# Selective scan: the fourth block of turned states alternates between two ways of being summed

## The diff under test

Odd steps (the slot's number is odd): block 3 is weighed by ScalarE into a fourth part of the SBUF buffer, and TensorE's second sum is 512 instead of 256 columns wide. Even steps: block 3 stays with VectorE's running sum, except in the first step of each quarter, which also goes to ScalarE so that the wide sum starts the bank. VectorE adds after each odd step's scan. TensorE waits for the running sum only before it turns an odd state. At a quarter's end ScalarE copies 1024 instead of 768 columns, and the turning back adds both parts of block 3, by two more matmuls.

```diff
-        hc = sb("hc", [P, HC_DEEP, 3 * DI])
+        hc = sb("hc", [P, HC_DEEP, 4 * DI])
...
-        y_t = sb("y_t", [P, 3 * DI])
+        y_t = sb("y_t", [P, 4 * DI])
...
+        def on_vector(j, slot):
+
+            return slot % 2 == 0 and not (isinstance(j, int) and j == 0)
...
-                nc.scalar.activation(hc[:, slot, 2 * DI:3 * DI], turned_block(2), ACT.Identity,
-                                     scale=c_col(quarter, 2, j)).then_inc(upper_weighed, 1)
+                for i in (2,) if on_vector(j, slot) else (2, 3):
+                    ins = nc.scalar.activation(hc[:, slot, i * DI:(i + 1) * DI], turned_block(i), ACT.Identity,
+                                               scale=c_col(quarter, i, j))
+                ins.then_inc(upper_weighed, 1)
...
             def add_last(quarter, j, n):
 
-                quarter, j = before(quarter, j)
                 total = y_last[:, quarter % 2, :]
                 dve.wait_ge(upper_turned, n + 1)
                 dve.wait_ge(upper_weighed, n + 1)
-                if isinstance(j, int) and j == 0:
-                    ins = nc.vector.tensor_scalar(total, turned_block(3), c_col(quarter, 3, j), None, ALU.mult)
+                if isinstance(j, int) and j == 2:
+                    nc.vector.tensor_scalar(total, turned_block(3), c_col(quarter, 3, j), None, ALU.mult)\
+                        .then_inc(last_added, 3 if quarter == 0 else 4)
                 else:
-                    dve.wait_ge(last_added, n)
-                    ins = nc.vector.scalar_tensor_tensor(out=total, in0=turned_block(3), scalar=c_col(quarter, 3, j),
-                                                         in1=total, op0=ALU.mult, op1=ALU.add)
-                ins.then_inc(last_added, 1)
+                    dve.wait_ge(last_added, n - 1)
+                    nc.vector.scalar_tensor_tensor(out=total, in0=turned_block(3), scalar=c_col(quarter, 3, j),
+                                                   in1=total, op0=ALU.mult, op1=ALU.add).then_inc(last_added, 2)
...
-                if not (isinstance(n, int) and n == 0):
+                if slot == 1 and not (isinstance(j, int) and j == 1):
                     add_last(quarter, j - 1, n - 1)
...
-            def turn_state(n, slot):
+            def turn_state(n, slot, first=False):
 
                 pe.wait_ge(scanned, n + 1)
-                for blocks, free, done in (((2, 3), (upper_weighed, last_added), upper_turned),
-                                           ((0, 1), (lower_weighed,), lower_turned)):
-                    for sem_free in free:
-                        after(pe, sem_free, n)
+                for blocks, free, done in (((2, 3), upper_weighed, upper_turned), ((0, 1), lower_weighed, lower_turned)):
+                    after(pe, free, n)
+                    if done is upper_turned and slot % 2 == 1 and not first:
+                        pe.wait_ge(last_added, n)
...
-                nc.tensor.matmul(banks[:, y_bank + 1, 0:DI], ident[:], hc[:, slot, 2 * DI:3 * DI], start=start, stop=stop)\
-                    .then_inc(summed, 1)
+                width = 2 * DI if start or slot % 2 == 1 else DI
+                nc.tensor.matmul(banks[:, y_bank + 1, 0:width], ident[:], hc[:, slot, 2 * DI:2 * DI + width],
+                                 start=start, stop=stop).then_inc(summed, 1)
...
-                pe.wait_ge(last_added, (quarter + 1) * NS)
+                pe.wait_ge(last_added, (quarter + 1) * NS - 1)
+                for k in range(CT):
+                    nc.tensor.matmul(banks[:, y_bank + k, 3 * P:4 * P], y_last[:, quarter % 2, k * P:(k + 1) * P],
+                                     ident[:], start=False, stop=False)
```

More of the change, by code:

```diff
@@ L395, in copy_y @@
                 after(act, y_turned, quarter)
-                nc.scalar.activation(y_t[:], banks[:, y_bank:y_bank + 2, :].rearrange("p a n -> p (a n)")[:, 0:3 * DI],
+                nc.scalar.activation(y_t[:], banks[:, y_bank:y_bank + 2, :].rearrange("p a n -> p (a n)"),
                                      ACT.Copy).then_inc(yt_copied, 1)
@@ L544, in _ @@
                 steps(nc.vector, dve_step_of, quarter, 2, 6)
-            add_last(QUARTERS - 1, NS - 1, QUARTERS * NS - 1)
             gate_y(QUARTERS - 1)
@@ L635, in turn_y @@
                     nc.tensor.matmul(banks[:, y_bank + k, :], skip_diag[:, k, :], u[:, k, cols], start=True, stop=False)
-                pe.wait_ge(last_added, (quarter + 1) * NS)
+                pe.wait_ge(last_added, (quarter + 1) * NS - 1)
+                for k in range(CT):
+                    nc.tensor.matmul(banks[:, y_bank + k, 3 * P:4 * P], y_last[:, quarter % 2, k * P:(k + 1) * P],
+                                     ident[:], start=False, stop=False)
                 for i in range(BLOCKS):
                     for k in range(CT):
-                        src = y_last[:, quarter % 2, k * P:(k + 1) * P] if i == 3 else \
-                            y_t[:, i * DI + k * P:i * DI + (k + 1) * P]
-                        ins = nc.tensor.matmul(banks[:, y_bank + k, i * P:(i + 1) * P], src, ident[:],
+                        ins = nc.tensor.matmul(banks[:, y_bank + k, i * P:(i + 1) * P],
+                                               y_t[:, i * DI + k * P:i * DI + (k + 1) * P], ident[:],
                                                start=False, stop=(i == BLOCKS - 1))
@@ L664, in _ @@
                     add_up(n0 - 1, (n0 - 1) % HC_DEEP, stop=True)
-                turn_state(n0 + 1, 1)
+                turn_state(n0 + 1, 1, first=True)
                 if quarter > 0:
```

## What the kernel has to compute

```
def step(h, inputs):
    d_t, B_t, C_t, u_t = inputs
    dA = jnp.exp(d_t[:, :, None] * A)
    h = h * dA + (d_t * u_t)[:, :, None] * B_t[:, None, :]
    y_t = jnp.einsum('bdn,bn->bd', h, C_t)
    return (h, y_t)
...
_, ys = jax.lax.scan(step, h0, seq)
y = jnp.transpose(ys, (1, 0, 2)) + u * D
y = y * jax.nn.silu(z)
out = y @ W_out
return residual + out
```

## Baseline

| | |
|---|---|
| time, median of 3 runs | 1987.69 us (1985.85 to 1991.8) |
| the profiled execution: its own time | 1988.91 us |
| its span in the profile | 1987.1 us |
| mean granted TensorE clock | 0.938 |
| stretch 300 to 364 us: VectorE busy | 64.00 us |
| the same: GpSimd, ScalarE, TensorE busy | 58.66, 60.48, 58.61 us |
| the same: granted clock | 1.00 |
| L288, GpSimd product, x256 | mean 2363 ns |
| L374, ScalarE decay, x512 | mean 683 ns |
| L384 and L388, ScalarE weighing of one block, x768 | mean 464 and 468 ns |
| L502, VectorE running sum, x252 | mean 457 ns |
| L511, VectorE scan, x256 | mean 2276 ns |
| L625 and L626, TensorE sums, 512 and 256 columns, x512 each | mean 596 and 380 ns |

### Its profile

One profiled execution on the slowest core, in us unless ns is written; L12 is line 12 of the kernel. 1 busy time (PEld: TensorE's weight loads), 2 busy tenths in 40 slices (PEclk: granted clock), 3 DMA queues, 4 the chain that ended last, 5 costly groups with the idle time before them and its releaser, 6 DMA issues. The chain is left out here.

```text
span 1987.1 us, 34815 instructions
## 1 busy us (share of the span) xinstructions
PE 1702.3 (86%) x9248; PEld 1279.1 (64%) x9248; DVE 1405.1 (71%) x2527; ACT 1273.1 (64%) x3960; POOL 1099.7 (55%) x1108
## 2 busy tenths in 40 slices
PE   5699999989999997899999999888899499997824
PEld 2465565566556554588888888755688278886623
DVE  6899989999999997466666666724232566665377
ACT  4689989989998996377777777613122355555223
POOL 1289979988998995055555555704444343121014
PEclk9599999999999999999999999998899699999965
DMA  1123323333333333100000001003355200001000
GB/s 40 52 94 103 101 86 103 102 95 96 103 102 91 100 104 108 68 5 8 8 8 8 8 5 38 1 10 114 123 174 162 59 1 1 0 0 48 0 18 22
DMA packets 65605, 117.81 MB, mean 59 GB/s; under 512 B 9315, under 2 KB 25835, under 8 KB 65115
## 3 DMA queue, kind: packets, MB, share of 16 engines
q1 hardware_dynamic: 59896, 94.24, 15.7%
q0 software_dynamic: 5600, 22.30, 3.4%
HBM read 108.27 MB, written 11.15 MB: 60 GB/s over the span
## 5 line engine op out<-in xcount | busy, mean ns | idle before, releaser
L288 POOL TENSOR_TENSOR m_work<-m_du,m_b_rows 128x1024 f32<-128x1024 f32 x256 | 604.7, 2363 | 142.0 <-DVE m_work L511 70.3
L511 DVE TENSOR_TENSOR_SCAN m_work<-m_banks,m_work 128x1024 f32<-128x1024 f32 x256 | 582.6, 2276 | 3.2 <-ACT m_banks L374 2.8
L374 ACT ACTIVATE m_banks<-m_delta,m_a_neg 128x510 f32<-128x510 f32 x512 | 332.7, 683 | 33.0 <-DVE m_work L511 3.5
L616 PE MATMUL m_banks<-m_ident,m_work 128*128 128x128 f32 x2048 | 276.2, 279 | 72.3 <-DVE m_y_last L502 51.0
L616 PEld LDWEIGHTS m_banks<-m_ident,m_work 128*128 128x128 f32 x2048 | 224.3, 143 | 161.4 <-DVE m_work L511 112.0
L963 ACT ACTIVATE c_e_b<-c_banks,c_nmax 128x77 f32<-128x77 f32 (+2 forms) x768 | 242.8, 341 | 74.8 <-DVE c_nmax L1066 73.8
L625 PE MATMUL m_banks<-m_hc,m_ident 128*128 128x512 f32 x512 | 263.2, 596 | 0.4
L875 POOL TENSOR_TENSOR c_e_b<-c_e_b,c_z_inv 128x154 f32<-128x154 f32 (+2 forms) x384 | 169.4, 470 | 162.2 <-DVE c_z_inv L1075 160.3
L388 ACT ACTIVATE m_hc<-m_banks,m_c_cols 128x256 f32<-128x256 f32 x512 | 213.0, 468 | 0.9 <-PE m_banks L616 0.8
L1794 ACT ACTIVATE h_e_b<-h_banks,h_nmax 128x256 f32<-128x256 f32 x256 | 118.8, 469 | 106.4 <-PE h_banks L1868 98.9
L626 PEld LDWEIGHTS m_banks<-m_hc,m_ident 128*128 128x128 f32 x512 | 97.6, 191 | 122.9 <-issue 122.9
(11 more groups left out here) (394 smaller groups left out, 2930.1 us busy)
## 6 DMA issues: line engine op xcount, KB each, us to landing
m_b_rows<-m_b_scratch SPq DMA_DIRECT2D x256, 256.0 KB, 3.1
c_weights<-in_c_weights SPq DMA_DIRECT2D x1, 3072.0 KB, 12.3
e_x_sorted<-in_e_fill SPq DMA_DIRECT2D x1, 2838.0 KB
e_rows<-e_x_sorted SPq DMA_DIRECT2D x22, 129.0 KB, 2.2
e_y_back<-e_y_pairs SPq DMA_DIRECT2D x8, 256.0 KB, 4.9
c_weights<-in_c_band SPq DMA_DIRECT2D x1, 1771.0 KB
c_v_b<-c_v_ap_scratch SPq DMA_DIRECT2D x8, 140.0 KB
x_res<-in_x SPq DMA_DIRECT2D x1, 1024.0 KB, 5.5
```

The source lines that it names most:

```text
L288: nc.gpsimd.tensor_tensor(bx[slot % 2].rearrange("p (k n) -> p k n", k=CT), du[:, :, cols], over_k(b_rows[:, slot, :]), ALU.mult).then_inc ...
L374: ins = nc.scalar.activation(time(decay[slot % 2])[:, 2 * k:2 * k + 2, 1:], time(delta[:, k, cols])[:, :, 1:], ACT.Exp, scale=a_neg[:, k, ...
L511: nc.vector.tensor_tensor_scan(state[slot], decay[slot], bx[slot], 0.0, ALU.mult, ALU.add)\
L616: ins = nc.tensor.transpose(turned_block(i)[:, k * P:(k + 1) * P], state[slot % 2][:, k * QUARTER + i * P:k * QUARTER + (i + 1) * P], iden ...
```

## On the chip

New time over old: 0.9947, so faster.

The kernel after took 1978.41 us (median of 5 runs, 1973.41 to 1980.69) against 1987.92 us before (5 runs, 1985.85 to 1991.80): a ratio of after to before of 0.9947, 95% interval 0.9929 to 0.9965, so 7 to 14 us less. The profiled execution of the kernel after was its fastest run (1973.41 us, span 1971.6 us), which is why the two spans differ by more, 15.5 us. The granted clock is 1.00 in the settled scan of both.

What follows compares the result with a forecast made beforehand. VectorE at 5.16 us a pair was taken to bound the scan, then ScalarE at 5.07: about 0.08 us in each of 128 pairs, 10 us, less some 2, about 8 us, gives 1980 us, between 1971 and 1993.

Steps and rivals of the forecast that it cites:

- The cause of the gain: Settled scan: VectorE bounds at 2.58 us a step; dropping every other running sum takes its pair from 5.16 to about 4.86.
- The new bound: Settled scan: the bound moves from VectorE at 5.16 us a pair to ScalarE at 5.07.
- ScalarE's pair: Settled scan: about 2.35 us for a step with three weighings and 2.72 with four, together 5.07 us.
- what is given back: ScalarE's loop overhead, plus the wider copy and two more sums at each quarter's end: some 2 us off the gain.
- its estimate: TensorE in the settled scan: 2.2 us a step, plus about 0.43 for one more 256-column sum, about 4.85 a pair.
- VectorE's new pair: VectorE in the settled scan: 5.16 us less one running sum of 0.30, about 4.86 us.
- The rival: Turning and weighing on single banks form a ring; ScalarE waits 0.2 us a pair, 5.27, about 2002 us; slower side 0.18.
- GpSimd: Settled scan: two products in 4.84 us, and 4.9 to 5.0 us a pair with its wait for the scan.

## Looking back

### Why the prediction came out right, and where it was off

Forecast were 1980 us (1971 to 1993) and, most likely, a gain above 0.3%; measured were 1978.41 us and 0.53% less (0.35 to 0.71). A pair below is two steps of the scan, an even and an odd one; settled pairs are those behind the first ten steps of each quarter; the scan stretch is from the first scan to the end of the last. Pitches are distances from start to start.

- **The cause of the gain.** VectorE was said to bound the settled scan at one scan plus one running sum a step, so that dropping every other running sum shortens a pair. That holds, and it is the main cause of the outcome: with the running sum of odd steps dropped and nothing put in its place, the settled pair fell from 5.146 to 4.91 us and the scan stretch by 27.2 us; with the same additions made but no running sum dropped, the pair stayed at 5.15 us (5.17 in one quarter) and the kernel took 1999.96 us against 1988.13.
- **The new bound.** ScalarE was forecast to take over. It did: the pair is 4.98 to 4.99 us with the fourth weighing, with or without TensorE's wide sum, and 4.91 us without the weighing. Four buffers for GpSimd's products, instead of two, left it at 4.98. ScalarE's starts show 2.31 us for its short step and 2.67 for its long one, with a pause of only 0.02 to 0.03 us in the pair.
- **The term that was mis-sized: ScalarE's pair.** It was put at 5.07 us and is 4.98. The starts read from the trace before (1.24 us for two decays, 0.36 for a weighing) add up to 2.32 and 2.68 us, 5.00 together; they were rounded up to 2.35 and 2.72. With a saving of only 0.16 us at stake in each pair, 0.07 us of rounding was almost half of it: forecast 0.08 us a pair (5.16 less 5.07 is 0.09), measured 0.163. On the short pitch itself the Trainium skill (ScalarE: Activation LUTs, section What ACT_TABLE_LOAD costs) says that activations back to back overlap by about 93 ns. In the trace before, a weighing lasts 464 ns at starts 0.36 us apart, an overlap of 0.10 us, which agrees. In the kernel after one reads 0.58 us at the same 0.36 us, an overlap of 0.22 us, which doesn't.
- **The second mis-sized term: what is given back.** Some 2 us were set aside for loop overhead and the quarters' ends. There is no loop overhead to be seen on ScalarE (its long and short steps repeat within 0.02 us), but the first ten steps of the quarters cost 5.3 us more in all. Dropping the running sums alone shortens them by 1.7 us; the additions bring 7.0 us, most of it TensorE's wide sum, which alone brings 6.6 (the fourth weighing alone 1.5). There TensorE adds up two states in a row, and the scan waits for the turning behind them, 1.11 instead of 0.68 us at one step. The prediction argued TensorE from the settled steps only. There it was right that TensorE lies below ScalarE: its estimate was about 4.85 us a pair, its starts give 4.75, and the wide sum alone left the pair at 4.91.
- **How the errors met.** The gain was forecast in all 128 pairs; 108 are settled. 17.6 us of gain in these, less 5.3, with 0.6 at the quarters' last steps, are 12.9 us off the scan stretch, against 8 forecast. The medians differ by 9.5 us; the untouched stages behind the scan differ by up to 9 us between profiles. The two sizing errors had opposite signs, and that the forecast came within 2 us of the median is partly luck.
- **A reading that was off and cost nothing.** The running sum was put at 0.30 us, the step of 2.58 less the scan's duration of 2.28, and VectorE's new pair at 4.86 us. By starts in the trace before, the scan takes 2.20 us (302.00 to 304.20) and the running sum 0.38 (304.20 to 304.58); VectorE's own pair is 4.76 us, seen with the additions left out and four product buffers. As VectorE isn't the bound of the kernel after, the time didn't depend on it.
- **The rival.** TensorE turns each state into PSUM banks that ScalarE must have weighed first, and it was feared that this ring would make ScalarE wait 0.2 us a pair. In the settled steps ScalarE pauses at most 0.03 us a pair, so the ring doesn't bind there. In the first steps TensorE's order of work costs time, as told above; that the ring has a part in it isn't shown.
- **GpSimd.** It was put at 4.9 to 5.0 us a pair with its wait for the scan. With the fourth weighing and the wide sum left out the pair stands at 4.91 us, and falls to 4.80 to 4.85 with four product buffers, so the size was right, just under ScalarE.

### What to carry to other kernels

When several engines stand within a few per cent of each other, the gain from unloading the fullest is its distance to the next, so that distance must be summed from start-to-start pitches, unrounded: here it was 0.16 us of 5.15, while the load taken off was 0.38 us of VectorE's work, and 0.24 us of the pair with nothing added in its place. Work moved to an engine with slack in the steady loop can still cost at the loop's edges, where that engine is the one waited for; cost both stretches apart. Of two engines that both read as full, take the added work from one at a time: the busy times alone named TensorE, and the runs showed ScalarE.

### What the runs showed that was not expected

- ScalarE's instructions read longer once it hardly ever waits, though it is no slower: two decays lasted 1.30 us before and 1.44 after, a mean of 683 and 802 ns, while their pitch stayed at 1.22 to 1.24 us. Taken as durations, they would have suggested 0.12 us of lost time for each decay.
- Four buffers for GpSimd's products, instead of two, brought an alternation of pairs, about 5.13 and 4.85 us (5.20 and 4.76 in the second quarter), around the unchanged mean of 4.98 us. The mean of many steps, not one step, tells the bound.
